# A chunked RWKV-7 recurrence in a two-block kernel: transposing the growing triangular inverse instead of growing its transpose beside it

## What was changed

Y is no longer grown. In each level X is transposed whole (`turn_x`, 128 x 128 at a time, one transpose for two heads) to PSUM bank 1, and ScalarE copies it to Y, which is now laid out with the head's parity on the partition halves and the chunk in the free dimension. The products therefore alternate between partition halves: `to_heads` reads chunk rows and writes head rows, `to_chunks` the other way, and each goes over all four 64 x 64 tiles of the array, where `per_head` used the two on the diagonal. The mask of each level is put on A by GpSimd ahead of the levels (`level_ab`), and z is evicted by a plain copy. The last level now updates X too, and one more transpose (`WHOLE`) follows it before `ta`. The staging copies by GpSimd are gone: `turn`, `a1`, `a2` and `a3` read the inputs where they are, `at` and `rt` sharing one tensor, and `at` is transposed by matmuls against `eye` into the new layout. `w0` and `ta` also use the four tiles.

```diff
 def turn(t, b):
-    pe.wait_ge(staged[b], t + 1)
...
-    for n, (a, c) in enumerate(((bt, kt), (ar, vt))):
+    for n, at, name in ((0, 0, "bt"), (0, 2, "kt"), (1, 2, "vt")):
         for h in range(EH):
-            pe.transpose(bank[b][:, n, h * P:(h + 1) * P], a[b][:, h, 0:P], ident[:, :])
-            mm = pe.transpose(bank[b][:, n, (2 + h) * P:(3 + h) * P], c[b][:, h, :], ident[:, :])
+            pe.transpose(bank[b][:, n, (at + h) * P:(at + h + 1) * P], part(name, t, b, slice(0, P), h), ident[:, :])
+    for half in range(EH):
+        for c in range(HALF_CHUNKS):
+            for par in range(2):
+                own, col = head_rows(par), (half * HALF_CHUNKS + c) * L
+                mm = pe.matmul(bank[b][own, 1, col:col + L], part("at", t, b, own, half, chunk_rows(c)), eye[own, :],
+                               start=True, stop=True, skip_group_check=True)
...
-def per_head(n, lhs, rhs, width=L):
+TILE_ORDER = ((0, 0), (1, 1), (1, 0), (0, 1))
+
+def to_heads(first, lhs, rhs):
     def stage(t, b):
-        for h, half, par in heads():
-            for c in range(HALF_CHUNKS):
-                r = chunk_rows(c)
-                mm = pe.matmul(bank[b][r, n, h * width:(h + 1) * width], lhs(b, r, h, half, par),
-                               rhs(b, r, h), start=True, stop=True, skip_group_check=True)
+        for half in range(EH):
+            for par, c in TILE_ORDER:
+                mm = pe.matmul(bank[b][head_rows(par), first + c, half * L:(half + 1) * L],
+                               lhs(b, chunk_rows(c), par, half), rhs(b, chunk_rows(c), 2 * half + par),
+                               start=True, stop=True, skip_group_check=True)
         mm.then_inc(made[b], 1)
+def to_chunks(first, rhs, width):
+    def stage(t, b):
+        for half in range(EH):
+            for par, c in TILE_ORDER:
+                mm = pe.matmul(bank[b][chunk_rows(c), first + par, half * width:(half + 1) * width],
+                               Y[b][head_rows(par), half, c, :], rhs(b, head_rows(par), half, c),
+                               start=True, stop=True, skip_group_check=True)
+        mm.then_inc(made[b], 1)
...
 def z(m):
     def stage(t, b):
-        pe_wait(pe, t, b, dve="x1" if m == 2 else f"x{m // 2}")
-        per_head(1, lambda b, r, h, half, par: ab[b][r, par, half, 0, :],
+        pe.wait_ge(level_made[b], t * len(INNER) + INNER.index(m) + 1)
+        pe_wait(pe, t, b, dve=f"x{m // 2}")
+        to_heads(2, lambda b, r, par, half: level_ab[INNER.index(m)][b][r, par, half, :],
                  lambda b, r, h: X[b][r, h, :])(t, b)
+def turn_x(m):
+    def stage(t, b):
+        if m == INNER[0]:
+            pe_wait(pe, t, b, act="w0")
+        if m == WHOLE:
+            pe_wait(pe, t, b, dve=f"x{m // 2}")
+        for half in range(EH):
+            mm = pe.transpose(bank[b][:, 1, half * P:(half + 1) * P],
+                              X[b][:, 2 * half:2 * half + 2, :].rearrange("p q c -> p (q c)"), ident[:, :])
+        mm.then_inc(made[b], 1)
 def xz(m):
     def stage(t, b):
-        if m == INNER[0]:
-            pe.wait_ge(y1_made[b], 2 * t + 2)
-        pe_wait(pe, t, b, dve=f"z{m}")
-        per_head(2, lambda b, r, h, half, par: Y[b][r, h, :], lambda b, r, h: Z[b][r, h, :])(t, b)
+        pe_wait(pe, t, b, dve=f"z{m}", act=f"y{m}")
+        to_chunks(2, lambda b, r, half, c: Z[b][r, half, c, :], L)(t, b)
-def zy(m):
...
 for m in INNER:                                        # TensorE's list
-    stages += [z(m), zy(m)] if m == INNER[-1] else [z(m), xz(m), zy(m)]
+    stages += [z(m), turn_x(m), xz(m)]
     stages += {INNER[0]: [ys0, hop0], INNER[2]: [ys1, hop1]}.get(m, [])
-stages += [ta_, r_, yv, gh_(0), gh_(1)]
+stages += [turn_x(WHOLE), ta_, r_, yv, gh_(0), gh_(1)]
...
 def z(m):                                              # VectorE
-    did(b, dve.tensor_tensor(Z[b][:, :, :], per_head(b, 1), over_heads(level_masks[:, LEVELS.index(m), :]), ALU.mult))
+    did(b, dve.tensor_copy(Z[b][:, :, :, :].rearrange("p h c l -> p c h l"), made_pairs(b)))
-def grow(kind, buf, n, m):
-    did(b, dve.tensor_tensor(buf[b][:, :, :], per_head(b, n), buf[b][:, :, :], ALU.add))
+def grow(m):
+    own_x = X[b][:, :, :].rearrange("p (h q) c -> p q h c", q=2)
+    did(b, dve.tensor_tensor(own_x, made_pairs(b), own_x, ALU.add))
...
+def turned_x(m):                                       # ScalarE
+    act.copy(Y[b][:, :, :, :].rearrange("p h c l -> p (h c l)"), bank[b][:, 1, 0:E]).then_inc(act_did[b], 1)
...
-def stage(t, b):                                       # GpSimd
-    pool.tensor_copy(ar[b][:, :, 0:P], src("at", t, b))
-    pool.tensor_copy(ar[b][:, :, P:2 * P], src("rt", t, b))
-    pool.tensor_copy(vt[b][:, :, :], src("vt", t, b))
-    pool.tensor_copy(kt[b][:, :, :], src("kt", t, b))
-    pool.tensor_copy(bt[b][:, :, :], src("bt", t, b)).then_inc(staged[b], 1)
...
+def by_level(t, b):
+    pool.wait_ge(dve_did[b], t * DVE_MARKS["each"] + DVE_MARKS["a1"])
+    if t:
+        pool.wait_ge(made[b], (t - 1) * PE_MARKS["each"] + PE_MARKS["ta"])
+    for i in range(len(INNER)):
+        pool.tensor_tensor(level_ab[i][b][:, :, :, :], ab[b][:, :, :, 0, :],
+                           levels_t[:, i, :].unsqueeze(1).unsqueeze(1).to_broadcast([P, 2, EH, L]), ALU.mult
+                           ).then_inc(level_made[b], 1)
```

More of the change, by code:

```diff
@@ L1726, with recurrence_phase @@
 INNER = [m for m in LEVELS if m > 1]
-PE_MARKS = marks_of("turn", "a1", "a2", "a3", "w0", *[f"{k}{m}" for m in INNER for k in ("z", "xz", "zy")
-                                                      if not (k == "xz" and m == INNER[-1])],
+WHOLE = L
+PE_MARKS = marks_of("turn", "a1", "a2", "a3", "w0", *[f"{k}{m}" for m in INNER for k in ("z", "t", "xz")], f"t{WHOLE}",
                     "ta", "r", "yv", "gh0", "gh1")
-DVE_MARKS = marks_of("a1", "a2", "x1m", "x1",
-                     *[f"{k}{m}" for m in INNER for k in ("z", "x", "y") if not (k == "x" and m == INNER[-1])],
+DVE_MARKS = marks_of("a1", "a2", "x1m", "x1", *[f"{k}{m}" for m in INNER for k in ("z", "x")],
                      "r", "g0", "d0", "g1", "d1")
-ACT_MARKS = marks_of("tok", "w0", "ta", "yp")
+ACT_MARKS = marks_of("tok", "w0", *[f"y{m}" for m in INNER], f"y{WHOLE}", "ta", "yp")
 HOP_MADE = marks_of("ys0", "hop0", "ys1", "hop1")
 HOP_DONE = marks_of("s0a", "s0", "s1a", "s1")
-def recurrence_phase(nc, data, ident, masks, level_masks, level1_t, eye, yt, loaded, pairs, vec, w, x, gated):
+def recurrence_phase(nc, data, ident, masks, level1, levels_t, eye, yt, loaded, pairs, vec, w, x, gated):
     with ExitStack() as ctx:
@@ L1744, in recurrence_phase @@
         bank = [ctx.enter_context(nc.psum_tensor(f"rc_bank{b}", [P, 4, 512], F32)) for b in range(B)]
-        bt, kt, vt = sb("bt", [P, EH, P]), sb("kt", [P, EH, P]), sb("vt", [P, EH, P])
-        ar = sb("ar", [P, EH, 2 * P])
+        at_rt = data["at_rt"][:, :, :, :, :].rearrange("p k h n c -> p k h (n c)")
         tok_b, tok_k, tok_v = sb("tok_b", [P, E]), sb("tok_k", [P, E]), sb("tok_v", [P, E])
-        aw = sb("aw", [P, RH, 2 * RN])
+        aw = sb("aw", [P, EH, HALF_CHUNKS, 2, RN])
         ab = sb("ab", [P, 2, EH, 2, L])
         ak = sb("ak", [P, 2, EH, 2, L])
-        X, Y, Z = sb("X", [P, RH, L]), sb("Y", [P, RH, L]), sb("Z", [P, RH, L])
+        X, Y, Z = sb("X", [P, RH, L]), sb("Y", [P, EH, HALF_CHUNKS, L]), sb("Z", [P, EH, HALF_CHUNKS, L])
+        level_ab = [sb(f"level_ab{m}_", [P, 2, EH, L]) for m in INNER]
         ta = sb("ta", [P, EH, 2, P])
@@ L1755, in recurrence_phase @@
         state = [sb(f"state{c}_", [P, EH, RN]) for c in range(2)]
-        made, dve_did, act_did, staged = sem("made"), sem("dve_did"), sem("act_did"), sem("staged")
-        y1_made = sem("y1_made")
+        made, dve_did, act_did = sem("made"), sem("dve_did"), sem("act_did")
+        level_made = sem("level_made")
         hop_made, hop_done, y_out = sem("hop_made"), sem("hop_done"), sem("y_out")
@@ L1767, in src, with part @@
             return flat(data[name])[:, :, ds(t * P + b * S, P)]
+        def part(name, t, b, rows, half, cols=slice(0, P)):
+            first = b * S + t * P
+            return flat(data[name])[rows, half, first + cols.start:first + cols.stop]
         def pe_wait(pe, t, b, dve=None, act=None):
@@ L1834, in stage @@
                                 mm = pe.matmul(bank[b][cols, banks[par], half * width:(half + 1) * width],
-                                               rows_of[b][r, half, cols], rhs(b, r, half, cols),
+                                               part(rows_of, t, b, r, half, cols), rhs(t, b, r, half, cols),
                                                start=True, stop=True, skip_group_check=True)
@@ L1838, in against_own, with both @@
                     return stage
-                def both(b, r, half, cols):
-                    return ar[b][r, half, :].rearrange("p (k c) -> p k c", k=2)[:, :, cols]
+                def both(t, b, r, half, cols):
+                    first = b * S + t * P
```

(86 more changed lines are left out.)

7 lines of the change are left out of this document (1 added, 6 removed).

## The computation

```python
def step(S, inp):
    rt, wt, kt, vt, at, bt = inp
    sa = jnp.einsum('bhij,bhj->bhi', S, at)
    S = S * wt[:, :, None, :] + sa[:, :, :, None] * bt[:, :, None, :] + vt[:, :, :, None] * kt[:, :, None, :]
    yt = jnp.einsum('bhij,bhj->bhi', S, rt)
    return (S, yt)
_, y = jax.lax.scan(step, S0, (rs, ws, ks, vs, as_, bs))
```

## Where the time went without the edit

| | before |
|---|---|
| median of three executions (lowest, highest) | 1314.34 us (1308.12, 1318.19) |
| span of the profiled execution, first to last instruction | 1310.9 us |
| the recurrence, 907.8 to 1157.5 us of the span | 249.7 us |
| TensorE busy there, granted clock there | 231.0 us, 0.99 |
| VectorE, ScalarE, GpSimd busy there | 164.9, 40.8, 63.8 us |
| TensorE idle before the recurrence's first transpose | 4.75 us |
| granted clock before and after the recurrence | 0.95, 0.94 |

### Profiler output for the unedited kernel

The page is one execution under the profiler, slowest core; times in us unless marked ns, Lnnn a source line. Parts: engine busy times, 40 slices in busy tenths (PEclk is TensorE's granted clock), DMA queues, the critical chain, the costliest instruction groups (busy, mean ns, idle before and its releaser), DMA issues. The chain is left out here.

```text
span 1310.9 us, 33666 instructions
## 1 busy us (share of the span) xinstructions
PE 1169.4 (89%) x13592; PEld 718.7 (55%) x13592; DVE 853.4 (65%) x1737; ACT 570.2 (43%) x860; POOL 252.3 (19%) x433
## 2 busy tenths in 40 slices
PE   5889998888989998879899959995999999979998
PEld 2534333333433433446677533443888888857775
DVE  8488887888878887247233374896666666653432
ACT  3417786777767787630233125542111111112221
POOL 4400100010001010301477101233312121400000
PEclk9959998999989999999899979996999999979999
DMA  4501112112221110330423300002000000000000
GB/s 140 79 3 28 32 31 31 30 31 40 42 33 30 31 30 5 125 106 17 139 93 105 125 32 0 1 1 80 4 4 4 4 4 4 4 1 8 9 16 32
DMA packets 33723, 50.24 MB, mean 38 GB/s; under 512 B 11979, under 2 KB 22059, under 8 KB 32811
## 3 DMA queue, kind: packets, MB, share of 16 engines
q1 hardware_dynamic: 29067, 36.82, 12.3%
q0 software_dynamic: 3744, 10.23, 2.5%
q10 hardware_dynamic: 768, 1.05, 0.2%
HBM read 23.89 MB, written 9.31 MB: 25 GB/s over the span
## 5 line engine op out<-in xcount | busy, mean ns | idle before, releaser
L675 DVE TENSOR_REDUCE at_block_max<-at_p_ring 128x4 f32<-128x512 f32 x576 | 361.1, 685 | 60.2 <-PE at_p_ring L577 35.1
L652 ACT ACTIVATE at_probs<-at_p_score,abias 128x1024 f32<-128x1024 f32 (+2 forms) x320 | 316.6, 1028 | 100.8 <-PE at_p_score L611 53.5
L577 PE MATMUL at_p_ring<-kt,qt 64*128 64x128 bf16 (+3 forms) x1152 | 187.4, 287 | 10.9 <-DVE at_block_max L675 6.7
L603 PE MATMUL at_p_score<-qt,kt 64*128 64x512 bf16 (+3 forms) x768 | 152.1, 335 | 26.7 <-ACT at_probs L652 11.1
L626 PE MATMUL at_p_out<-at_probs,at_vs 128*32 128x512 f32 (+3 forms) x1536 | 166.6, 506 | 0.6 <-ACT at_probs L652 0.6
L577 PEld LDWEIGHTS at_p_ring<-kt,qt 64*128 64x128 bf16 x1152 | 71.5, 96 | 109.6 <-DVE at_block_max L675 86.6
L603 PEld LDWEIGHTS at_p_score<-qt,kt 64*128 64x128 bf16 x768 | 41.3, 94 | 98.8 <-ACT at_probs L652 71.0
L718 POOL TENSOR_TENSOR at_shift<-shift,at_row_max 128x16 f32<-128x16 f32 x32 | 7.0, 219 | 400.3 <-DVE at_row_max L681 400.3
L2105 ACT COPY rc_ta<-rc_bank 128x256 f32<-128x256 f32 x32 | 10.3, 375 | 149.0 <-PE rc_bank L1859 149.0
L611 PE MATMUL at_p_score<-key_mask,mask_rows 64*128 64x64 bf16 (+1 forms) x768 | 68.6, 202 | 0.0
L2247 PE MATMUL fi_p_in<-fi_xt,w_in 128*128 128x512 f32 x128 | 64.2, 626 | 0.7 <-ACT fi_xt L2283 0.7
(11 more groups left out here) (347 smaller groups left out, 2155.8 us busy)
## 6 DMA issues: line engine op xcount, KB each, us to landing
qt<-qparts SPq DMA_DIRECT2D x96, 64.0 KB, 2.4
kt<-kparts SPq DMA_DIRECT2D x96, 64.0 KB, 2.5
rows<-moe_chosen SPq DMA_DIRECT2D x4, 1024.0 KB, 4.8
w_routed<-in_w_routed_dram SPq DMA_DIRECT2D x1, 2816.0 KB
x<-in_x_dram SPq DMA_DIRECT2D x4, 512.0 KB, 8.5
moe_table<-rows SPq DMA_DIRECT2D x4, 512.0 KB, 2.7
out_dram<-x SPq DMA_DIRECT2D x4, 512.0 KB, 2.9
w_down<-in_w_down_dram SPq DMA_DIRECT2D x1, 1408.0 KB
```

The lines of the kernel that those rows point to most:

```text
L577: mm = pe.matmul(bank[:, col:col + nb * P], qt[nxt][h * ROWS:(h + 1) * ROWS, pair, t * P:(t + 1) * P], kt[nxt][h * ROWS:(h + 1) * ROWS, pa ...
L603: mm = pe.matmul(score[:, h, i * w:(i + 1) * w], kt[now][h * ROWS:(h + 1) * ROWS, pair, key * P:(key + 1) * P], qt[now][h * ROWS:(h + 1) * ...
L652: act.activation(probs[g % PROBS][:, :, 0:len(pairs) * w], p_score[g % 2][:, :, 0:len(pairs) * w], ACT.Exp, bias=abias[:, c * TPB + key:c ...
L675: dve.tensor_reduce(dst, src, AX.X, ALU.max).then_inc(s["fill_used"], 1)
```

## On the chip

Slower: a run takes 1.0% more time than it did.

The kernel became slower: 1325.72 us (median of 10 executions, 1318.59 to 1332.09) against 1310.87 us before (median of 10), a ratio of 1.0101 with a 95% interval of 1.0076 to 1.0125. The prediction was 1299 us, with a range of 1284 to 1315. The profiled execution has a span of 1330.1 us and a time of its own of 1332.09 us, the longest of the ten, so its trace shows a little more loss than the median.

What follows compares the result with a forecast made beforehand. The prediction took TensorE to bound the recurrence's levels. Rounds of 28.6 instead of 30.4 us give 14 us over eight, staging copies 1.5 to 2 more, about 16 us together: 1299 us, range 1284 to 1315.

Steps and rivals of the forecast that it cites:

- The levels were bound by TensorE and become a chain of 2.65 us: Five doubling levels per round: TensorE-bound at 3.07 us each, becoming a dependence chain of about 2.65 us, a gain of 0.4.
- The masks delay the second sequence by 0.9 us: Round's masks: GpSimd makes ten of 0.73 us in a row; sequence 1's first comes about 0.9 us after z needs it.
- the sum: Adding the gains and costs along one round of the recurrence, giving 28.6 instead of 30.4 us.
- The start of a round, with its transposes: Stretch of a round ahead of the levels; the prediction stated no cost for it.
- A round of 28.6 us: One of the recurrence's eight rounds: 28.6 instead of 30.4 us, giving 14 us over eight.
- the forecast gain: Recurrence rounds: 28.6 instead of 30.4 us each, 14 us over eight rounds.
- The full clock stays, and its loss is the unlikely side: TensorE in the recurrence: forecast time counts no clock loss; being slower by over 1% had chance 0.11.
- the strongest way to lose: Recurrence: TensorE, no longer busy over 90%, loses its full clock in new pauses; some 1338 us; slower side's chance 0.11.
- the slower side: Whole kernel: slower by over 1%, chance 0.11.
- The case named for it: Recurrence: a quarter of TensorE's work at half speed, a round growing by about 5 us, kernel some 1338 us.
- The staging copies' 1.5 to 2 us ahead of the first transpose: Ahead of the first transpose: the staging copies give another 1.5 to 2 us, beyond the rounds' 14 us.

## Afterwards

### Why the prediction was wrong

**The main cause of the measured outcome is GpSimd's level masks, through two pauses of TensorE ahead of level 2 in every round and, more than through the waits themselves, through the lower clock that followed them.** One pause is a wait for the first sequence's X add, which took 0.99 us beside the masks, the other a wait for the second sequence's first mask. By median round, without the first:

| kernel | round | clock in the rounds |
|---|---|---|
| before the change | 30.53 us | 1.00 |
| changed, masks on VectorE | 29.04 us | 1.00 |
| changed, masks on GpSimd, pauses filled by 3 + 3 idle matmuls | 30.62 us | 1.00 |
| changed | 32.64 us | 0.82 to 0.95 |

So the rest of the change (transposes, four tiles, no staging) brings 1.5 us a round, the waits for masks and the stretched add take 1.6 us, and the clock takes another 2.0 us. Seven rounds of 2.0 us are 14 us, and the idle matmuls made the changed kernel 14 us faster (ratio to before 0.9994 instead of 1.0101). That the two agree so closely is partly luck: between the traces of these two kernels the seven rounds differ by 18.3 us, as two rounds of the changed kernel (37.50 and 34.19 us) also held a pause of 1.7 to 1.8 us that no mask made.

Point by point:

- *The levels were bound by TensorE and become a chain of 2.65 us.* Right. At full clock, with the masks on VectorE, X adds of neighbouring levels without a state step between them start 2.71 us apart, and 3.07 before. From the first z of a round to `ta` the kernel before took 17.9 us, the one with the masks on VectorE 15.9, and the one with masks on GpSimd and filled pauses 16.8.
- *The masks delay the second sequence by 0.9 us.* Right in size: 0.90 us in the trace. What the sum left out is the other pause: the first X add took 0.99 us beside GpSimd's masks instead of 0.43, and the first z came 0.66 us later (3.99 us after the round's start instead of 3.33, before the change and with the masks on VectorE alike).
- *The start of a round, with its transposes, was given no cost.* This step failed by 0.75 us a round. Transposing `at` by eight small matmuls instead of two transposes made the stretch from the round's first transpose to the first `a1` product 2.63 us long (971.95 to 974.58 us), against 1.88 us before (970.57 to 972.45), both at full clock. The timeline of the changed kernel:

```profile
971.95 0.44 PE L1825 MATMUL rc_bank<-ident,bt 128*128 128x128 f32 x2
...
972.75 0.68 PE L1830 MATMUL rc_bank<-eye,at_rt 64*64 64x64 f32 x16
```

- *A round of 28.6 us.* With these two terms the sum is 30.0 us, against 30.6 us measured with the idle matmuls at full clock; the last 0.6 us is traced to no stage. By waits alone the change would have come out even (30.62 us a round against 30.53), so the forecast gain had already been lost here.
- *The full clock stays, and its loss is the unlikely side.* This step failed, and it made the change a loss instead of even. I named it as the strongest way to lose and gave the slower side 0.11. I had counted 1.4 us less work per level and a new pause for the mask, and then priced the pause only as a wait. The trace shows TensorE busy for 2.27 of the 4 us around the two pauses, a clock of 0.68 there and of 0.50 in the next 4 us. The case named for it, a quarter of TensorE's work at half speed and 5 us a round, was larger than what came, 2.0 us. Clocks of 0.90 and 0.95 over a round (the second and the third) are some 6.5 and 3.2 us at the lower level, and half of these, the loss if TensorE had no slack there, is 3.3 and 1.6 us.
- *The staging copies' 1.5 to 2 us ahead of the first transpose.* Right: with the masks on VectorE, TensorE's idle time there fell from 4.75 to 2.86 us. But the first round gave it back. In that kernel it ran at a clock of 0.70 and took 34.1 us, where the kernel before took 27.9, which eats 6 of the 11 us that the other seven rounds gained; its ratio was 0.9982 (0.9953 to 1.0011). Adding one idle matmul to each level of its first round brought that round to 30.3 us in the profiled execution and the ratio to 0.9934 (0.9907 to 0.9962).

The Trainium skill, "TensorE: Matmul & The Clock Gate", section "HAM oscillation — how this bites in real kernels", describes a kernel whose TensorE waits between bursts of matmuls and falls to the lower clock in each pass of its loop. The trace agrees in kind, with a clock of 0.50 behind the pauses of a round and 1.00 again before the next. The section prices it as half of the time at the lower clock. By that rule the 59 us here would cost 29 us, an estimate. What came back when the clock was held up was 14 us by the medians of the executions, and 19.5 us between the eight rounds of the changed kernel's trace and of the one with filled pauses; the measurement decides.

### What to carry to other kernels

When a change takes work off TensorE and leaves it waiting, price the pauses twice, as waits and as the clock that the stages behind them get, and look at the granted clock of the stretch first when a sum of waits does not come out. A helper engine's results should come in the order in which the consumer needs them, and at a time when they do not hold up another engine: the same 80 masks made the kernel 1% slower than before in one order, and no slower in another that also started them 0.75 us later. Whether the clock is the cause can be tested cheaply by filling the pauses with matmuls that nobody reads, but size the filling by rows of the same kind of matmul, or it becomes the delay.

### What the runs showed of the hardware

- Short pauses moved the clock. In the changed kernel's second to eighth rounds two pauses of 0.9 to 1.0 us stood ahead of the stretch at the lower clock. With the masks on VectorE, pauses of 0.2 to 0.66 us stood in every level, and the clock was 1.00 over whole rounds.
- The same levels ran at either clock. In the first round of the kernel with the masks on VectorE the clock was 0.50 from 922 to 938 us, with a busy time of 3.7 to 3.8 us in each 4 us. In its later rounds it was 1.00 over the whole round, with 24.8 us busy in 29.0. The first round:

```profile
922.00:926.00 4.00, 3.70 (x84) 3.02 (x84) 2.13 (x6) 0.75 (x2) 0.00 (x0) 0.50 0.01 4
926.00:930.00 4.00, 3.77 (x96) 3.09 (x90) 1.78 (x5) 0.74 (x2) 0.00 (x0) 0.50 0.01 4
930.00:934.00 4.00, 3.76 (x81) 2.97 (x74) 2.16 (x6) 0.75 (x2) 0.00 (x0) 0.50 0.02 4
934.00:938.00 4.00, 3.73 (x52) 2.63 (x55) 1.16 (x3) 1.49 (x4) 0.00 (x0) 0.50 0.00 0
```

- TensorE also paused with nothing in the profile to wait for. Such pauses add up to 0.5 us in the recurrence before the change and to 4.9 us after it, and to 3.2 us with the masks on VectorE. They did not all move the clock. In the changed kernel's fourth round one of 1.77 us stood in the middle of `gh`, the clock was 0.50 from 1038 to 1042 us, and the round took 37.50 us. In its seventh round one of 1.70 us stood in the middle of a z stage, and the clock stayed at 1.00 from 1126 to 1134 us:

```profile
1128.31 0.38 PE L1868 MATMUL rc_bank<-rc_X,rc_level_ab 64*64 64x64 f32 x9 [1.70 <-issue]
```

  What makes these pauses was not tried.
- A VectorE add of two SBUF tensors took 0.99 us at the same point of all eight rounds while GpSimd multiplied SBUF tensors, and 0.42 us without GpSimd. With the masks in the other order and started later, and GpSimd as busy, it took 0.42 us in seven rounds and 0.96 us in the first, where it started 1.40 us after GpSimd's row instead of 1.33. The Trainium skill, "GPSIMD Engine Reference", section "1. Specifications", says that GpSimd shares its SBUF interfaces with VectorE and contends with instructions of two SBUF inputs. The 0.99 us agree with that; why a start 0.07 us earlier goes with 0.42 us stays open.
